# A feed-forward's second half spread over the tiles of the attention that follows it

**Profiler page.** One profiled execution on the slowest core, in us unless ns is written; L12 is line 12 of the kernel. 1 busy time (PEld: TensorE's weight loads), 2 busy tenths in 40 slices (PEclk: granted clock), 3 DMA queues, 4 the chain that ended last, 5 costly groups with the idle time before them and its releaser, 6 DMA issues.

```text
span 973.0 us, 16250 instructions
## 1 busy us (share of the span) xinstructions
PE 814.3 (84%) x5354; PEld 694.0 (71%) x5354; DVE 586.0 (60%) x1363; ACT 361.1 (37%) x816; POOL 490.9 (50%) x530
## 2 busy tenths in 40 slices
PE   6999999999897688878887877499888888885584
PEld 6888888676766478878887876388777777774463
DVE  4545544357564899789888874276555555342374
ACT  4333333343132232112122212347656556565241
POOL 0001100353212378778777766607777777777221
PEclk9999999999999799999999988599999999997798
DMA  6089950000000091111111111239999999980693
GB/s 214 1 284 338 327 177 0 13 1 1 0 1 1 11 289 62 50 54 57 55 55 56 54 44 66 82 107 360 379 345 350 320 309 328 307 274 1 256 378 143
DMA packets 90853, 149.59 MB, mean 154 GB/s; under 512 B 15544, under 2 KB 70795, under 8 KB 88722
## 3 DMA queue, kind: packets, MB, share of 16 engines
q1 hardware_dynamic: 75410, 114.89, 35.8%
q0 software_dynamic: 15360, 33.67, 9.5%
HBM read 87.37 MB, written 69.50 MB: 161 GB/s over the span
## 4 chain that ended last, share of the span: by engine, by line
PE 49%; DVE 14%; DMA 11%; issue 9%; POOL 7%; ACT 3%; POOLq 0%; SPq 0%; DVEq 0%; ACTq 0%
PE bank L856 13%; DMA results<-sb_y_block,sb_result_places 8%; DVE sb_pv L1112 6%; PE attention_o L393 5%; POOL results L1397 4%; PE attention_s L366 4%; PE bank L524 4%; PE bank L1310 3%; PE bank L542 3%; PE bank L1325 2%; DMA sb_pv<-results 2%; PE bank L1295 2%; PE bank L848 2%; PE bank L1421 2%; PE bank L836 2%
## 5 line engine op out<-in xcount | busy, mean ns | idle before, releaser
L1397 POOL DMA_INDIRECT results<-sb_y_block,sb_result_places x192 | 189.7, 988 | 82.5 <-issue 70.9
L1019 POOL DMA_INDIRECT rows<-sb_rows_to_send,sb_row_index x128 | 125.9, 983 | 36.7 <-issue 36.1
L856 PE MATMUL bank<-sb_ident,sb_pv 128*128 128x128 f32 x1024 | 135.9, 297 | 0.0
L856 PEld LDWEIGHTS bank<-sb_ident,sb_pv 128*128 128x128 f32 x1024 | 131.9, 212 | 0.6 <-issue 0.5
L1365 DVE TENSOR_TENSOR sb_inter_ffn<-sb_inter_ffn,bank 64x256 f32<-64x256 f32 x208 | 88.1, 424 | 40.2 <-ACT sb_inter_ffn L1343 34.7
L1310 PE MATMUL bank<-sb_gated_ffn,sb_w_block 128*128 128x128 f32 x768 | 103.5, 279 | 0.0
L989 POOL TENSOR_TENSOR sb_prod<-sb_rope 128x1024 f32<-128x1024 f32 x32 | 74.8, 2357 | 44.0 <-ACT sb_rope L937 43.2
L1325 PE MATMUL bank<-sb_w_block,sb_inter_ffn 64*128 64x128 f32 x768 | 70.4, 303 | 29.9 <-DVE sb_inter_ffn L1365 28.8
L1310 PEld LDWEIGHTS bank<-sb_gated_ffn,sb_w_block 128*128 128x128 f32 x768 | 95.2, 195 | 0.1
L1352 ACT COPY sb_y_block<-bank 128x256 f32<-128x256 f32 x192 | 62.2, 375 | 68.3 <-PE bank L1325 42.0
L1325 PEld LDWEIGHTS bank<-sb_w_block,sb_inter_ffn 64*128 64x128 f32 x768 | 51.7, 191 | 43.6 <-DVE sb_inter_ffn L1365 34.8
(11 more groups left out here) (229 smaller groups left out, 1631.3 us busy)
## 6 DMA issues: line engine op xcount, KB each, us to landing
rows<-sb_zero SPq DMA_DIRECT2D x4, 6168.0 KB, 46.1
sb_w_block<-in_experts SPq DMA_DIRECT2D x128, 192.0 KB
sb_x_block<-rows SPq DMA_DIRECT2D x128, 128.5 KB
sb_w_block<-in_experts SPq DMA_DIRECT2D x32, 384.0 KB
sb_x_block<-rows SPq DMA_DIRECT2D x32, 257.0 KB
sb_prod<-results SPq DMA_DIRECT2D x8, 1024.0 KB, 7.0
sb_pv<-results SPq DMA_DIRECT2D x8, 1024.0 KB, 7.2
results<-sb_y_block,sb_result_places POOLq DMA_INDIRECT x192
```

What stands on the lines that cost most here:

```text
L856: mm = pe.matmul(self.bank("aT", t)[:, P * kc:P * kc + P], self.pv[:, g, 8 * kc:8 * kc + 8, :].rearrange("p h n -> p (h n)"), self.ident[: ...
L1019: pool.indirect_dma_start(self.xs[:], bass.IndirectOffsetOnAxis(self.idx[:, t, kk:kk + 1], 0), self.stage[:, t % 2, kk, :], None).then_inc ...
L1397: pool.indirect_dma_start(self.z[:], bass.IndirectOffsetOnAxis(self.to[:, r, blk:blk + 1], 0), self.yev[:, r, blk, :], None, bounds_check= ...
```

**Old kernel.**

- Time, median of 3: 975.2 us (972.51 to 978.24)
- Profiled execution, its own time: 974.85 us
- Its span in the trace: 973.0 us
- TensorE (PE) busy: 814.3 us, 84%
- VectorE (DVE) busy: 586.0 us, 60%
- ScalarE (ACT) busy: 361.1 us, 37%
- GpSimd (POOL) busy: 490.9 us, 50%

**Task.**

```python
x = _layernorm(x + _L0_attn_ref(x, ...))
x = _layernorm(x + _L0_ffn_ref(x, ...))      # 256 -> 1024 -> 256
x = _layernorm(x + _L1_attn_ref(x, ...))
x = _layernorm(x + _L1_ffn_ref(x, ...))      # 64 experts, top 8, shared expert

# L0_ffn
gate = jax.nn.silu(_qmatmul(x, w_gate, s_gate))
up = _qmatmul(x, w_up, s_up)
return _qmatmul(gate * up, w_down, s_down)

# L1_attn: q, k, v of shape (b, s, 16, 16); q and k turned by apply_rope
scores = jnp.einsum('bshd,bstd->bsht', q, k) / jnp.sqrt(jnp.float32(HD))
weights = jax.nn.softmax(scores, axis=-1)
attn = jnp.einsum('bsht,bstd->bshd', weights, v)
return attn.reshape(b, s, HIDDEN) @ wo.T
```

**Modification.** The first 16 blocks stay one a slot. Blocks 16 to 31 are laid into tiles 1 to 10 of the heads, one or two a tile, with the steps of a block (gates, silu, fuse, high and low half, down) at lags of their own; the last two chunks end in tiles 6 and 11. All blocks form a high and a low half ahead of the down product, where the last 18 took one product in full float32. The value projection gets a bank of its own; the two sets of banks and the idle matmuls begin at tile 12 or behind it. The exponentials of the shared expert's gate are taken in two groups. Table loads of ScalarE for exponential and silu are set by hand.

```diff
-    SPLIT = 14
+    DENSE = 16
+    SPARSE = {16: (1, 6), 17: (2, 6), 18: (3, 2), 19: (3, 6), 20: (4, 2), 21: (4, 6), 22: (5, 2), 23: (5, 6),
+              24: (7, 2), 25: (7, 6), 26: (8, 2), 27: (8, 6), 28: (9, 2), 29: (9, 6), 30: (10, 2), 31: (10, 6)}
+    SPARSE_ENDS = {2: (6, 3), 3: (11, 3)}
...
+    def _plan(self):
+        heads_at = self.IT + self.TAIL - 1
...
+        for m in range(self.M):
+            if m < self.DENSE:
+                lags = {"gates": 0, "silu": 0, "fuse": 0, "high": 0, "low": 0, "down": 1}
+                at = m
+            else:
+                tile, part = self.SPARSE[m]
+                at = heads_at + SPACING * tile + part
+                if part == 2:
+                    lags = {"gates": 0, "silu": 4, "fuse": 5, "high": 5, "low": 6, "down": 8}
+                else:
+                    lags = {"gates": 0, "silu": 1, "fuse": 2, "high": 4, "low": 5, "down": 4}
+            for kind, lag in lags.items():
+                self.plan[kind].setdefault(at + lag, []).append(m)
...
+    def turn_bank(self, ch):
+        return self.p_g if ch else self.p_t
...
     def pe_down(self, pe, m):
-        if m < self.SPLIT:
-            pe.wait_ge(self.il_ready, m + 1)
-            parts = (self.ih, self.il)
-        else:
-            pe.wait_ge(self.inter_ready, m + 1)
-            parts = (self.inter,)
+        pe.wait_ge(self.il_ready, m + 1)
...
+GATES = {13: (0, 14), 15: (14, 16)}
-BANKS = {"qk": 0, "xT": 1, "logit": 1, "rank": 1, "prob": 1, "v": 0, "table": 1, "aT": 2, "o": 2}
-ALONE = 3
+BANKS = {"qk": 0, "xT": 1, "logit": 1, "rank": 1, "prob": 1, "table": 1, "aT": 2, "o": 2}
+V_BANK = 6
+ALONE = 12
...
     def _project_v(self, pe, t):
+        if t == 0:
+            pe.wait_ge(self.x_split, 2)
         self._keep_awake(pe, t)
...
-            if "gate" in steps:
-                nc.scalar.activation(self.sig[:, t:t + 1], self.logit[:, t, EXPERTS:EXPERTS + 1], ACT.Exp, scale=-1.0).then_inc(self.gate_exp, 1)
+            if "gate" in steps and t in GATES:
+                s = slice(*GATES[t])
+                act.wait_ge(self.l_out, t + 1)
+                nc.scalar.activation(self.sig[:, s], self.logit[:, s, EXPERTS], ACT.Exp, scale=-1.0).then_inc(self.gate_exp, 1)
...
# ScalarE, in each slot
-                    ffn.act(act, slot)
+                    if slot < ffn.DENSE:
+                        ffn.act_silu(act, slot)
+                    for m in ffn.at("high", slot):
+                        ffn.act_high(act, m)
+                    ffn.act_end(act, slot)
+                    if slot >= ffn.DENSE:
+                        for m in ffn.at("silu", slot):
+                            ffn.act_silu(act, m)
                     heads.act(act, slot - HEADS_AT)
-                    if slot < ffn.M or slot >= FIRST - 8:
+                    if slot == ffn.DENSE or slot > ffn.DENSE and ffn.at("silu", slot) and not ffn.at("silu", slot + 1):
+                        heads.load_table(act, ACT.Exp)
+                    if ffn.at("silu", slot + 1) or ffn.at("silu", slot + 2) or slot >= FIRST - 1:
                         heads.load_silu(act, slot - HEADS_AT)
...
# TensorE, in each slot
-                    ffn.pe_gates(pe, slot)
+                    if slot < ffn.DENSE:
+                        ffn.pe_gates(pe, slot)
                     attention.pe(pe, slot + T0)
-                    ffn.pe_down(pe, slot - 1)
-                    ffn.pe_end(pe, slot)
+                    if slot <= ffn.DENSE:
+                        for m in ffn.at("down", slot):
+                            ffn.pe_down(pe, m)
+                        ffn.pe_end(pe, slot)
...
                     heads.pe(pe, slot - HEADS_AT)
+                    if slot > ffn.DENSE:
+                        for m in ffn.at("down", slot):
+                            ffn.pe_down(pe, m)
+                        for m in ffn.at("gates", slot):
+                            ffn.pe_gates(pe, m)
+                        ffn.pe_end(pe, slot)
```

More of the change, by code:

```diff
@@ L482, in __init__ @@
         self.M = self.NCH * self.IT
-        self.END = self.M + self.TAIL
         self.norm = Norm(k, c, half, "ffn")
+        self._plan()
         def for_ffn(name):
@@ L502, in __init__, with at @@
         self.xl_out = for_ffn("xl_out")
+    def _plan(self):
+        heads_at = self.IT + self.TAIL - 1
+        self.plan = {kind: {} for kind in ("gates", "silu", "fuse", "high", "low", "down")}
+        self.ends = {}
+        for m in range(self.M):
[11 more added lines that the diff above has]
+                self.plan[kind].setdefault(at + lag, []).append(m)
+        for ch in range(self.NCH):
+            if ch in self.SPARSE_ENDS:
+                tile, part = self.SPARSE_ENDS[ch]
+                first = heads_at + SPACING * tile + part
+            else:
+                first = self.IT * (ch + 1)
+            for k in range(self.TAIL):
+                self.ends[first + k] = (ch, k)
+        self.END = max(self.ends) + 1
+    def at(self, kind, slot):
+        return self.plan[kind].get(slot, ())
     def ended(self, slot):
-        ch, r = divmod(slot, self.IT)
-        return (ch - 1, r) if 1 <= ch <= self.NCH and r < self.TAIL else (None, None)
+        return self.ends.get(slot, (None, None))
+    def turn_bank(self, ch):
+        return self.p_g if ch else self.p_t
     def pair(self, ch, r):
@@ L514, in pe_gates @@
     def pe_gates(self, pe, m):
-        if m >= self.M:
-            return
         ch, i = divmod(m, self.IT)
+        if i == 0 and ch >= 2:
+            pe.wait_ge(self.xl_out, 2 * ch)
         for dst, w, done, freed in ((self.p_g, self.wg, self.g_ready, self.gated_ready),
@@ L527, in pe_down @@
     def pe_down(self, pe, m):
-        if not 0 <= m < self.M:
-            return
         ch, i = divmod(m, self.IT)
-        if m < self.SPLIT:
-            pe.wait_ge(self.il_ready, m + 1)
-            parts = (self.ih, self.il)
-        else:
-            pe.wait_ge(self.inter_ready, m + 1)
-            parts = (self.inter,)
+        pe.wait_ge(self.il_ready, m + 1)
         if i == 0 and ch:
@@ L539, in pe_down @@
         for hc in range(2):
[L540 to L543, removed]
+            for j, x in enumerate((self.ih, self.il)):
+                mm = pe.matmul(self.p_y[hc][:], self.wd[:, i, P * hc:P * hc + P], x[:, m % 2, :],
+                               start=i == 0 and j == 0, stop=i == self.IT - 1 and j == 1)
         mm.then_inc(self.down_done, 1)
@@ L556, in pe_end @@
                 for hc in range(2):
-                    mm = pe.transpose(self.p_t[:, 256 * j + P * hc:256 * j + P * hc + P],
+                    mm = pe.transpose(self.turn_bank(ch)[:, 256 * j + P * hc:256 * j + P * hc + P],
                                       self.acc[:, hc, P * (2 * r + j):P * (2 * r + j) + P], self.ident[:])
@@ L567, in pe_end, with act_silu, act_high, act_end @@
                 for j in range(2):
-                    mm = pe.transpose(self.p_t[:, 256 * hc + P * j:256 * hc + P * j + P],
+                    mm = pe.transpose(self.turn_bank(ch)[:, 256 * hc + P * j:256 * hc + P * j + P],
                                       self.X[:, 4 * ch + 2 * r + j, P * hc:P * hc + P], self.ident[:])
             mm.then_inc(self.xT_ready, 1)
[L573 to L585, removed]
+    def act_silu(self, act, m):
+        act.wait_ge(self.g_ready, m + 1)
+        if m >= 2:
+            act.wait_ge(self.inter_ready, m - 1)
+        self.nc.scalar.activation(self.gated[:, m % 2, :], self.p_g[:], ACT.Silu,
+                                  scale=self.s_gu[:, 0, m % self.IT:m % self.IT + 1]).then_inc(self.gated_ready, 1)
+    def act_high(self, act, m):
+        act.wait_ge(self.inter_ready, m + 1)
+        if m >= 2:
+            act.wait_ge(self.down_done, m - 1)
+        self.nc.scalar.copy(self.ih[:, m % 2, :], self.inter[:, m % 2, :]).then_inc(self.ih_ready, 1)
+    def act_end(self, act, slot):
+        nc = self.nc
         ch, k = self.ended(slot)
@@ L596, in act, with pool_low, pool_end @@
             nc.scalar.copy(self.XH[:, :, self.pair(ch, r)],
[L597 to L607, removed]
+                           self.turn_bank(ch)[:].rearrange("p (c n) -> p c n", c=2)).then_inc(self.xh_out, 1)
+    def pool_low(self, pool, m):
+        pool.wait_ge(self.ih_ready, m + 1)
+        if m >= 2:
+            pool.wait_ge(self.down_done, m - 1)
+        self.nc.gpsimd.tensor_tensor(self.il[:, m % 2, :], self.inter[:, m % 2, :], self.ih[:, m % 2, :].bitcast(F32),
+                                     ALU.subtract).then_inc(self.il_ready, 1)
+    def pool_end(self, pool, slot):
         ch, k = self.ended(slot)
@@ L614, in dve_fuse @@
     def dve_fuse(self, dve, m):
-        if m >= self.M:
-            return
         dve.wait_ge(self.gated_ready, m + 1)
         dve.wait_ge(self.u_ready, m + 1)
-        if 2 <= m < self.SPLIT + 2:
+        if m >= 2:
             dve.wait_ge(self.ih_ready, m - 1)
             dve.wait_ge(self.il_ready, m - 1)
```

(37 more changed lines are left out.)

**After the run.** Run time went down by 1.2%.

The median went from 975.85 us (four runs of the kernel before) to 964.08 us (four runs): 11.8 us less, a ratio of 0.988 with a 95% interval of [0.985, 0.991]. The change made the kernel faster by 1.2%, a gain that is small but clear of the noise. It is less than half of the 28 us that were forecast, and the time lies at the very edge of the range, 0.08 us above it.

The account below looks back on a forecast made before the run. The row of second-attention tiles was taken to set the end, with TensorE bounding the stretch around tile 1 and VectorE busiest in a tile alone. Terms: -57 + 29 = -28 us, giving 947 us, range 931 to 964 us.

Parts of the forecast that it names:

- the 28 us that were forecast: Whole kernel: net gain, -57 us in the first tiles plus 29 us given back later.
- the range: Whole kernel: forecast time between 931 and 964 us, around 947 us.
- tile 0 comes 7 us earlier: First tile of the second attention: its value product comes about 7 us earlier once the blocks leave.
- the next two take 20 us each: Tiles 1 and 2: 20 us each, where they took 47.4 and 42.9 us before.
- together 57 us: Tiles 0 to 2: tile 2's value product comes about 57 us early.
- 22 us a tile: Tiles 3 to 11, loaded with blocks: 22 us each, against 17.4 us for the first and 19.3 us after it.
- about 3 us more for waits: Chunk ends within tiles 3 to 11: waits add about 3 us to the 26 us given back.
- 29: Tiles 3 to 11: us given back in all, 26 us from loaded tiles plus about 3 us of chunk-end waits.
- The sign: Whole kernel: faster, chance 0.88; within half a per cent 0.06; slower 0.06.
- The stall of in-order queues on one another: Rival in loaded tiles: 26.5 us each, nine give back 66 us, time 984 us; chance of slower 0.06.
- the 947 us that the sum gave: Whole kernel: predicted time after the net -28 us.
- its two parts: Attention tiles: tile 2 about 57 us early, and 29 us given back by the later tiles.

Follow-up runs that it names:

- the run where both inputs lay in SBUF: Against the changed kernel, ends of chunks 2 and 3 add the old rows to themselves, not the feed-forward's result, without waiting for TensorE's turn; 960.07 us, one run.

**Why the prediction was wrong.**

**Main cause.** Taking sixteen blocks of the feed-forward out of the first three tiles of the attention made tile 2 ready 48.7 us earlier (337.53 to 288.87 us), and tiles 3 to 11 gave back 39.4 of them (171.8 us before, 211.2 after), so 8.65 us were left at the last tile and 11.8 us in the time. (A tile's place is given by its value product on VectorE.) The share that was not foreseen lies in the chunk ends: a chunk is 512 rows of the feed-forward, and its end adds and norms the result and turns it for the next stage. The two tiles in which chunks 2 and 3 end take 32.7 us each, 12.2 us more than a tile with two blocks and no end. VectorE stands still for 8 us in each, at an addition whose input TensorE turns only behind the previous tile's transposes and output and the down products, while the tile's own sums stand behind it in VectorE's queue. Chunk 1's end holds VectorE for 7.43 us at tile 1 in the same way. How much of this the places of these steps cost was shown by moving them and nothing else: with chunk 1's last turn ahead of the value transposes the kernel took 955.21 us instead of 964.08, with the steps that follow the turns of chunks 2 and 3 two slots (a quarter of a tile) later in the queues 956.54 us, and with both, and one copy a slot earlier, 943.51 us. In that last run tile 1 is 7.5 us shorter, and the two tiles beside each end of chunks 2 and 3 are 4.3 and 2.6 us shorter (53.05 to 48.77, 53.54 to 50.97). So at chunk 1's end the places cost about what VectorE waited there, and at the other two only a part of the 12 us; the other 6.2 us of the gain up to the last tile come from tiles without an end, four of which ran at a higher granted clock.

**The first tiles.** The prediction was that tile 0 comes 7 us earlier and the next two take 20 us each, together 57 us. Measured: 3.5 us (247.16 to 243.64), 24.58 and 20.65 us, together 48.7. The mechanism, a stretch bound by TensorE that loses its blocks, was right. Two terms were mis-sized, and chunk 1's end stands in both. The 20 us for tile 1 had no wait for it; without that wait, in the run with the one turn moved, the interval was 17.05 us. Ahead of tile 0 its first addition starts when it did before the change, since VectorE waits longer there for the turn, as the rows before and after show; only the way from there to the product became shorter (13.7 to 10.1 us).

```profile
233.45 0.69 DVE L641 TENSOR_TENSOR sb_y_ffn<-bank,sb_X 128x512 f32<-128x512 f32 x1 [1.35 <-PE bank L557]
...
233.58 0.69 DVE L666 TENSOR_TENSOR sb_y_ffn<-bank,sb_X 128x512 f32<-128x512 f32 x1 [4.40 <-PE bank L584]
```

**The loaded tiles.** The prediction was 22 us a tile, as down products and gates stand before the value projection on TensorE. The seven tiles of the nine without a chunk end take 145.7 us, 20.8 us each, better than that; but two of them are not fully loaded (tile 3 has the down products of one block, tile 7 of none), and the five with two blocks take 105.8 us, 21.2 us each. The mechanism was right and on the path: with whole float32 down products in place of the halves, in the same places, a loaded tile took 23.8 us at a granted clock of 0.93, against 22.1 us at 0.92 with the halves, and the kernel 981.47 us, slower than before the change. So with the chunk ends in these places the spreading paid only with the cheaper products; the prediction named the split halves nowhere as a condition. The Trainium skill's page "Perfetto Trace Analysis", section "Optimization Strategy", says that interleaving regimes with different contended engines may help. The trace agrees for the first three tiles, by 48.7 us, of which tiles 3 to 11 handed back 39.4.

**The chunk ends: the step that failed.** The prediction gave them "about 3 us more for waits", with their work shared among the tiles. For tiles 6 and 11 this made 2 x 22 + 3 = 47 us; they took 65.5 us, 18.5 us more, with 8 us in each spent waiting at one addition. Against that the other seven took 8.3 us less than 7 x 22, and the net miss in tiles 3 to 11 is 39.4 - 29 = 10.4 us. With the 8.3 us of the first tiles it makes the whole difference between the 28 us that were forecast and what the last tile shows (8.65 us), but for 0.65 us.

**The sign and the rest.** Faster was right. The stall of in-order queues on one another had been named, but as a threat to every loaded tile and through silu, exponential and banks. None of these shows among the longest waits of the loaded tiles, which are the fuse's for the gates and the statistics' for the output, 2.0 us each at most. With the chunk ends in better places the time, 943.51 us, is near the 947 us that the sum gave, and there too its two parts come out close: tile 2 is 57.6 us early (57 forecast) and tiles 3 to 11 hand back 25.8 us (29). Within the parts that is luck: tile 0 came 3.5 us early and not 7, the next two tiles took less than 20 us each, and ends that cost more than forecast were offset by loaded tiles of 20.5 us and not 22.

**What stays open.** Even in the run with both moves the ends of chunks 2 and 3 still cost 7.8 and 10.0 us of their two tiles, 4.9 and 4.3 us of it VectorE's work; how much of the rest is the chain of exchanges, how much the lower granted clock and, in tile 12, the DMA traffic was not separated. Also not run was a kernel that leaves the blocks in the first three tiles and only gives them the halves. An estimate from two loaded tiles: the down products and gates between output and value projection took 3.83 us with the halves (345.92 to 349.75) and 5.29 us whole (349.72 to 355.01), about 0.7 us a block, so some 13 us of TensorE for the 18 blocks that had whole products. That is as much as the whole change gained, and so it is not shown that the spreading, as the change laid it out, gained anything over the halves alone; with both moves the kernel is 32.4 us below the kernel before, beyond that estimate.

**What to carry to other kernels.**

When work is laid into another pipeline's slots, its price is not only its busy time but also the distance between the queues. Look, at the slot where each step is put, how far the engine that waits runs ahead of the engine that feeds it: here VectorE reached a chunk end's addition 8 us before TensorE had turned its input. Put a waiting step behind whatever is ready on its own queue, move all of a chain's steps and not one (the wait came back at GpSimd's scatters and at ScalarE's copy), and add up the tiles one by one after the change, as two of nine took 65.5 of 211.2 us and held most of the loss.

**What the runs showed of the hardware that was not expected.**

The length of a tile goes with the granted clock. Before the change the tiles from 432.95 and from 451.15 us had nearly the same work (VectorE busy 16.26 and 16.55 us) and took 18.20 us at a granted clock of 1.00 and 20.18 us at 0.92. In the first, 32 value transposes took 3.79 us; in the second, 5.42 us, at a granted clock of 0.77 to 0.81 between 455 and 463 us, as part of them ran at the lower of the two levels (1.2 and not 2.4 GHz). TensorE had done the same ahead of them in both: 12 idle matmuls, then a wait of 1.90 us for VectorE. So the idle matmuls did not prevent the fall. After the change four of the seven tiles without a chunk end, which have no idle matmuls, ran at 1.00 (three of them in 20.5 us), two at 0.92 (22.16 and 22.13 us) and one at 0.87; tiles 6 and 11, in which TensorE had waited for VectorE at the chunk end (4.0 us at the longest), showed 0.82.

An addition of 128x512 on VectorE took 0.69 us with one input in PSUM, and 2.91 us in the run where both inputs lay in SBUF and GpSimd was multiplying and then subtracting beside it; it ended at 365.04 us, about half a microsecond after GpSimd's subtraction at 364.49. In the same run the same addition took 0.68 us at 372.18 us, when GpSimd was idle (from 372.10 to 373.63 us), so it was not SBUF by itself that made it slow. The Trainium skill's page "SBUF — State Buffer", section "SBUF: two separate sides", says that a VectorE operation with two SBUF inputs and a GpSimd operation that reads SBUF exclude one another for a whole instruction. The trace agrees with it, by those 2.2 us.
